# A rounding step written with more elementwise instructions: five candidates in one stage, a bitwise search in another

## The chip, the cores and the metric

The kernel runs as one program on the 8 NeuronCores of one Trainium2 chip. Each core works on half of the rows of one of four sequences; no core waits for another. The time of a run is the device time of the slowest core in microseconds (us). Lower is better.

## What is computed

One transformer layer on x of 4 x 2048 x 2048 float32: attention with 16 heads, then a feed-forward block whose inputs are rounded to whole numbers between -128 and 127. Cut to what matters:

```python
def _quant_input(x):
    s = 127.0 / jnp.clip(jnp.max(jnp.abs(x), axis=-1, keepdims=True), 1e-05, None)
    return jnp.clip(jnp.round(x * s), -128.0, 127.0) / s

x = x + attention(layernorm(x), Wq, Wk, Wv, Wo)
xq = _quant_input(layernorm(x))                 # 2048 wide
x1, x3 = jnp.split(xq @ w13.T, 2, axis=-1)      # each 5632 wide
gated = jnp.square(relu(x1)) * x3
inner = rmsnorm(gated) * norm_w
iq = _quant_input(inner)                        # 5632 wide
x = x + iq @ w2.T
```

## The kernel before, in words

Each core owns 1024 rows, in 8 blocks of 128 rows (index tc). The program is fully unrolled: every loop of the source is written out as instructions, and each engine carries out its own in order. Waits between engines are semaphores written by hand. The stages follow one another with almost no overlap:

1. Layer norm of x into lnx (lines 133 to 222).
2. Attention, head by head, TensorE most of the time (lines 249 to 433).
3. The output projection plus the residual (L484, L497). Its result x1 goes to memory.
4. **The first rounding stage**, lines 522 to 637. For each of the 8 row blocks: ScalarE makes the sums (L546, L548), VectorE the scales and the normalised rows; VectorE computes u1 = value times scale + 0.5 (L588); ScalarE casts u1 to int32 and back (L591, L593), which gives a whole number k close to u1. VectorE then finds the floor of u1 from k: for several candidates k + d it tests whether the candidate is greater than u1, adds up the 0/1 results, and subtracts (L596 to L612), which leaves minus the floor in xqt as bf16. TensorE transposes xqt (L628), VectorE copies it out of PSUM into xqfm (L636). The tiles are 128 x 2048 float32. ScalarE's first work for the next block waits for L612.
5. The first feed-forward product, 11 slices of 512 columns (L695), with the gating on ScalarE and VectorE (L710 to L734).
6. **The second rounding stage**, lines 771 to 862: the same as stage 4 for the gated rows. They are 5632 wide and are worked in two halves of 2816, so 16 halves in all (8 blocks x 2). For each: u2 on VectorE (L796), two casts on ScalarE (L800, L802, result k in fr2), the chain of candidate tests on VectorE (L807 to L835, 15 instructions, result iqtm as bf16), 22 transposes on TensorE (L850) and three copies back into the arena on VectorE (L860). The tiles u2, fr2, f6a, f6b, f6c exist once, so one half follows the other.
7. The second feed-forward product (L914) with the residual (L927, L936). The first loads of w2 (L890) wait on GpSimd's queue for the last copy of stage 6, since their space is that of stage 6's tiles.

Every VectorE instruction of the two chains is followed by `v.drain()`, an instruction that holds VectorE until what it wrote is there. In both chains an instruction is one of two kinds: `tensor_tensor` (two tiles in, one out) or `tensor_scalar` (one tile and a constant in, one out).

Of the kernel before, what the change touches and what calls it, by code (L numbers as in the profile page):

```python
# [13 lines left out]
ADD = AluOpType.add  # L14
SUB = AluOpType.subtract
MUL = AluOpType.mult
MOD = AluOpType.mod
MAXOP = AluOpType.max
ISGT = AluOpType.is_gt
EPS = 1e-5  # L20


# [10 lines left out]
def build_program(T, D, H, F):  # L33
# [53 lines left out]
    def r2(tc, k):  # L87
        return rows2[:, tc * 16 + k: tc * 16 + k + 1]

    sT = Sem(es0.enter_context(nc.semaphore("sT")))  # L90
    sV = Sem(es0.enter_context(nc.semaphore("sV")))
# [22 lines left out]
    def _(_sy):  # L114
# [3 lines left out]
        v = nc.vector  # L118
# [8 lines left out]
        g.memset(ones1f[:], 1.0)  # L127
        g.memset(epsc[:], EPS).then_inc(sG.h, 1)
        dA.inc(64)
# [62 lines left out]
        for ts in range(NTS):  # L192
# [11 lines left out]
            for c in range(DC):  # L204
                sl = (kk % 2) * 512
                if kk >= 2:
# [14 lines left out]
                                op=SUB).then_inc(sV.h, 1)  # L221
# [230 lines left out]
        for esl in range(NES):  # L452
# [11 lines left out]
            for tc in range(NBQ):  # L464
# [28 lines left out]
                if idx4 >= 2:  # L493
# [6 lines left out]
                                op=ADD).then_inc(sV.h, 1)  # L500
# [14 lines left out]
        lntmp = esP5.enter_context(nc.sbuf_tensor("lntmp", [128, D], F32))  # L515
        u1 = esP5.enter_context(nc.sbuf_tensor("u1", [128, D], F32))
        xqt = esP5.enter_context(nc.sbuf_tensor("xqt", [128, D], BF16))
        it5 = esP5.enter_context(nc.sbuf_tensor("it5", [128, D], I32))
        f5a = esP5.enter_context(nc.sbuf_tensor("f5a", [128, D], F32))
        f5b = esP5.enter_context(nc.sbuf_tensor("f5b", [128, D], F32))  # L520
        f5c = esP5.enter_context(nc.sbuf_tensor("f5c", [128, D], F32))
# [6 lines left out]
        for tc in range(NBQ):  # L528
# [14 lines left out]
            else:  # L543
# [26 lines left out]
                            op0=MUL, op1=ADD).then_inc(sV.h, 1)  # L570
# [4 lines left out]
            v.drain()  # L575
            v.tensor_scalar(r2(tc, R_MX1), r2(tc, R_MX1), EPS, None, op0=MAXOP)
            v.drain()
# [15 lines left out]
            s.copy(lntmp[:], it5[:]).then_inc(sS.h, 1)  # L593
            ev_kf = sS.inc()
            v.wait_ge(sS.h, ev_kf)
            v.tensor_scalar(f5b[:], lntmp[:], 1.0, None, op0=ADD)  # L596
            v.drain()
            v.tensor_tensor(f5c[:], f5b[:], u1[:], op=ISGT)
            v.drain()
            v.tensor_tensor(f5a[:], lntmp[:], u1[:], op=ISGT)  # L600
            v.drain()
            v.tensor_tensor(f5a[:], f5a[:], f5c[:], op=ADD)
            v.drain()
            v.tensor_scalar(f5b[:], f5b[:], -2.0, None, op0=ADD)
            v.drain()
            v.tensor_tensor(f5c[:], f5b[:], u1[:], op=ISGT)
            v.drain()
            v.tensor_tensor(f5a[:], f5a[:], f5c[:], op=ADD)
            v.drain()
            v.tensor_scalar(f5a[:], f5a[:], -1.0, None, op0=ADD)  # L610
            v.drain()
            v.tensor_tensor(xqt[:], f5a[:], lntmp[:], op=SUB).then_inc(sV.h, 1)  # L612
            ev_q1[tc] = sV.inc()
# [130 lines left out]
        for tc in range(NBQ):  # L744
# [12 lines left out]
            v.drain()  # L757
            v.tensor_scalar(r2(tc, R_TMP), r2(tc, R_TMP), EPS, None, op0=MAXOP)
            v.drain()
# [15 lines left out]
        u2 = esF65.enter_context(nc.sbuf_tensor("u2", [128, FH], F32))  # L775
        fr2 = esF65.enter_context(nc.sbuf_tensor("fr2", [128, FH], F32))
        it6 = esF65.enter_context(nc.sbuf_tensor("it6", [128, FH], I32))
        f6a = esF65.enter_context(nc.sbuf_tensor("f6a", [128, FH], F32))
        f6b = esF65.enter_context(nc.sbuf_tensor("f6b", [128, FH], F32))
        f6c = esF65.enter_context(nc.sbuf_tensor("f6c", [128, FH], F32))  # L780
        iqtm = esF65.enter_context(nc.sbuf_tensor("iqtm", [128, FH], BF16))
# [5 lines left out]
        for tc in range(NBQ):  # L787
            for fh in range(2):
                hf = tc * 2 + fh
                base6 = tc * F + fh * FH  # L790
                v.wait_ge(sV.h, ev_rows6[tc])
                if hf == 0:
                    v.wait_ge(sT.h, ffn1_T)
                    v.wait_ge(sS.h, ffn1_rms_last)
                v.drain()
                v.tensor_scalar(u2[:], arena[:, base6: base6 + FH], r2(tc, R_RSS2), 0.5,  # L796
                                op0=MUL, op1=ADD).then_inc(sV.h, 1)
                ev_u2v = sV.inc()
                s.wait_ge(sV.h, ev_u2v)
                s.copy(it6[:], u2[:])  # L800
                s.drain()
                s.copy(fr2[:], it6[:]).then_inc(sS.h, 1)  # L802
                ev_kf6 = sS.inc()
                v.wait_ge(sS.h, ev_kf6)
                if prev_hf is not None:
                    v.wait_ge(sT.h, ev_iqtr_last[prev_hf])
                v.tensor_tensor(f6a[:], fr2[:], u2[:], op=ISGT)  # L807
                v.drain()
                v.tensor_scalar(f6b[:], fr2[:], 1.0, None, op0=ADD)
                v.drain()  # L810
                v.tensor_tensor(f6c[:], f6b[:], u2[:], op=ISGT)
                v.drain()
                v.tensor_tensor(f6a[:], f6a[:], f6c[:], op=ADD)
                v.drain()
                v.tensor_scalar(f6b[:], f6b[:], 1.0, None, op0=ADD)
                v.drain()
                v.tensor_tensor(f6c[:], f6b[:], u2[:], op=ISGT)
                v.drain()
                v.tensor_tensor(f6a[:], f6a[:], f6c[:], op=ADD)
                v.drain()  # L820
                v.tensor_scalar(f6b[:], f6b[:], -3.0, None, op0=ADD)
                v.drain()
                v.tensor_tensor(f6c[:], f6b[:], u2[:], op=ISGT)
                v.drain()
                v.tensor_tensor(f6a[:], f6a[:], f6c[:], op=ADD)
                v.drain()
                v.tensor_scalar(f6b[:], f6b[:], -1.0, None, op0=ADD)
                v.drain()
                v.tensor_tensor(f6c[:], f6b[:], u2[:], op=ISGT)
                v.drain()  # L830
                v.tensor_tensor(f6a[:], f6a[:], f6c[:], op=ADD)
                v.drain()
                v.tensor_scalar(f6a[:], f6a[:], -2.0, None, op0=ADD)
                v.drain()
                v.tensor_tensor(iqtm[:], f6a[:], fr2[:], op=SUB).then_inc(sV.h, 1)  # L835
                ev_iqt[hf] = sV.inc()
                for r in range(nrt6):
                    n8 = min(8, HCH - r * 8)
                    bco = (r % 2) * 1024
                    t.wait_ge(sV.h, ev_iqt[hf])  # L840
                    if (hf, r - 2) in ev_iqe:
                        t.wait_ge(sV.h, ev_iqe[(hf, r - 2)])
                    elif prev_hf is not None and (prev_hf, r) in ev_iqe:
                        t.wait_ge(sV.h, ev_iqe[(prev_hf, r)])
                    else:
                        t.wait_ge(sV.h, ffn1_gated_last)
                    ins = None
                    for ii in range(n8):
                        c = r * 8 + ii
                        ins = t.matmul(PS[:, bco + ii * 128: bco + ii * 128 + 128],  # L850
                                       iqtm[:, c * 128:(c + 1) * 128], idp[:],
                                       start=True, stop=True)
                    ins.then_inc(sT.h, 1)
                    ev_tr = sT.inc()
                    ev_iqtr_last[hf] = ev_tr
                    v.wait_ge(sT.h, ev_tr)
                    srcap = PS[:, bco: bco + n8 * 128].rearrange("p (c w) -> p c w", w=128)
                    dsta = arena[:, base6: base6 + FH].rearrange(
                        "p (c w) -> p c w", w=128)[:, r * 8: r * 8 + n8, :]
                    v.tensor_copy(dsta, srcap).then_inc(sV.h, 1)  # L860
                    ev_iqe[(hf, r)] = sV.inc()
                prev_hf = hf
# [17 lines left out]
        for e2 in range(NES2):  # L880
# [12 lines left out]
            for tc in range(NBQ):  # L893
# [39 lines left out]
                if idx7 >= 2:  # L933
# [3 lines left out]
                                op=ADD).then_inc(sV.h, 1)  # L937
# [83 lines left out]
```

## Time and profile before

| what | us |
|---|---|
| median of the 2 timed runs | 4475.24 |
| the 2 runs | 4411.88, 4538.61 |
| the profiled execution, its own time | 4417.13 |
| its span on the slowest core (core 3) | 4415.6 |
| the spans of all 8 cores | 4393.6 to 4415.6 |

The profile gives for each engine when each instruction ran and what ended its wait. Stages are found by the start times of their lines, and the busy time of an engine within a stage by a table of windows. The granted clock is the share of TensorE's full clock (2.4 GHz) that it was given; 0.50 is 1.2 GHz.

### The profile page before, as it was taken

What the parts mean: (1) busy time and instruction counts of PE and PEld (TensorE: products, weight loads), DVE (VectorE), ACT (ScalarE), POOL (GpSimd) and SP (SyncE); (2) the same over time, 40 slices, a digit from 0 to 9 for tenths busy, and PEclk for the clock granted to TensorE, in tenths of its full rate; (3) what the DMA queues carried; (4) which work ended last, traced back from release to release, by engine and by line L of the source; (5) the groups of instructions that cost most, each with busy time, mean ns of one, the idle gap of its engine ahead of it and who ended that gap; (6) DMA issues with size and microseconds to landing.
All of it is one profiled execution on the core that took longest, in us unless ns stands there. A gap on an engine that the chain in (4) does not pass through costs nothing.

```text
span 4415.6 us, 36622 instructions; the slowest of 8 cores (4393.6 to 4415.6 us)
## 1 busy us (share of the span) xinstructions
PE 2250.5 (51%) x14000; PEld 1296.8 (29%) x14000; DVE 1574.4 (36%) x1558; ACT 634.5 (14%) x1004; POOL 113.1 (3%) x111
## 2 busy tenths in 40 slices
PE   4147877877877867100465666566600000000899
PEld 1024444444444433000222222222200000000788
DVE  2632122122122111377111111111178888887000
ACT  0011121121122110122011111211110000110000
POOL 1000000000000000000000000000000000000000
PEclk7568887887877879555787788778855555555999
DMA  7311211211311135210333222223200000001874
GB/s 105 97 57 15 29 15 15 29 15 15 29 15 15 15 55 122 81 37 10 54 54 57 39 38 38 38 39 45 32 0 0 0 0 0 0 0 14 126 125 99
DMA packets 238907, 173.87 MB, mean 39 GB/s; under 512 B 104432, under 2 KB 219120, under 8 KB 237584
## 3 DMA queue, kind: packets, MB, share of 16 engines
q0 software_dynamic: 200720, 112.79, 19.8%
q1 hardware_dynamic: 38016, 58.74, 4.6%
q8 instruction: 115, 1.88, 0.2%
q14 instruction: 56, 0.46, 0.0%
HBM read 267.39 MB, written 16.78 MB: 64 GB/s over the span
## 4 chain that ended last, share of the span: by engine, by line
PE 39%; DVE 32%; DMA 13%; ACT 8%; issue 5%; DVEq 1%; ACTq 1%; SPq 1%; POOL 0%; POOLq 0%
PE PS L695 15%; PE PS L279 13%; DMA xrl<-x1sp 5%; PE PS L421 3%; DMA xts<-xtm 3%; DVE rzrow L390 2%; PE PS L371 2%; PE PS L334 2%; DMA xsl<-xfm 2%; ACT gt L715 1%; ACT Ebuf L355 1%; DVE mxacc L727 1%; DVE arena L724 1%; DVE gt L721 1%; PE PS L396 1%
## 5 line engine op out<-in xcount | busy, mean ns | idle before, releaser
L695 PE MATMUL PS<-w13sl,xqfm 128*128 128x512 bf16 x2816 | 654.4, 397 | 431.3 <-ACT gt L734 402.8
L279 PE MATMUL PS<-lnx,wqkv_sb 128*128 128x512 bf16 x2560 | 557.5, 380 | 56.5 <-DVE lnx L219 34.3
L695 PEld LDWEIGHTS PS<-w13sl,xqfm 128*128 128x128 bf16 x2816 | 284.6, 102 | 800.9 <-issue 499.1
L850 PE MATMUL PS<-idp,iqtm 128*128 128x128 bf16 x352 | 42.6, 307 | 828.8 <-DVE iqtm L835 818.8
L721 DVE TENSOR_TENSOR gt<-gt,PS 128x512 f32<-128x512 f32 x88 | 60.4, 687 | 905.8 <-ACT gt L715 905.8
L279 PEld LDWEIGHTS PS<-lnx,wqkv_sb 128*128 128x128 bf16 x2560 | 249.9, 98 | 360.4 <-issue 63.5
L914 PE MATMUL PS<-w2sl,arena 128*128 128x256 bf16 x2816 | 310.3, 274 | 28.9 <-DMA w2sl<-w2t 28.9
L914 PEld LDWEIGHTS PS<-w2sl,arena 128*128 128x128 bf16 x2816 | 276.8, 98 | 62.4 <-issue 29.2
L850 PEld LDWEIGHTS PS<-idp,iqtm 128*128 128x128 bf16 x352 | 35.0, 140 | 836.7 <-issue 836.7
L313 DVE CAST vt<-PS 128x1024 bf16<-128x1024 f32 x32 | 37.7, 1219 | 587.7 <-PE PS L307 587.7
L355 ACT ACTIVATE Ebuf<-PS 128x512 bf16<-128x512 f32 (+1 forms) x320 | 172.4, 554 | 176.7 <-DVE PS L345 114.5
L628 PE MATMUL PS<-idp,xqt 128*128 128x128 bf16 x128 | 14.9, 309 | 310.6 <-DVE xqt L612 310.6
L334 PE MATMUL PS<-qf,kf 128*128 128x128 bf16 x1152 | 144.7, 284 | 50.6 <-ACT Ebuf L355 48.4
L710 ACT ACTIVATE rsb<-PS,rows 128x512 bf16<-128x512 f32 x88 | 59.3, 674 | 708.3 <-PE PS L695 708.3
L371 PE MATMUL PS<-Ebuf,ones_c 128*1 128x128 bf16 x1152 | 123.7, 277 | 56.5 <-ACT Ebuf L355 47.7
L484 PE MATMUL PS<-wosl,attnout 128*128 128x512 bf16 x512 | 122.6, 400 | 54.0 <-DVE stg L497 32.3
L800 ACT CAST it<-u 128x2816 int32<-128x2816 f32 x16 | 40.6, 2538 | 706.5 <-DVE u L796 706.5
L936 DVE TENSOR_TENSOR ost<-ost,xrl 128x256 f32<-128x256 f32 x64 | 27.2, 425 | 317.5 <-DMA xrl<-x1sp 277.0
L421 PE MATMUL PS<-Ebuf,vt 128*128 128x128 bf16 x1152 | 125.9, 256 | 27.2 <-DVE rzb L402 27.2
L334 PEld LDWEIGHTS PS<-qf,kf 128*128 128x128 bf16 x1152 | 96.4, 124 | 95.6 <-issue 91.4
L396 PE MATMUL PS<-rzrow,ones1f 1*128 1x512 f32 x64 | 59.9, 1089 | 117.5 <-DVE rzrow L390 117.5
L371 PEld LDWEIGHTS PS<-Ebuf,ones_c 128*1 128x1 bf16 x1152 | 91.5, 104 | 79.0 <-issue 77.3
(124 smaller groups left out, 2435.6 us busy)
## 6 DMA issues: line engine op xcount, KB each, us to landing
w13sl<-w13t POOLq DMA_DIRECT2D x22, 2048.0 KB, 16.3
wqkv_sb<-wqkv POOLq DMA_DIRECT2D x48, 512.0 KB, 10.2
w2sl<-w2t POOLq DMA_DIRECT2D x8, 2816.0 KB, 22.6
xsl<-xfm SPq DMA_DIRECT2D x64, 256.0 KB, 2.7
xbbf<-xfm POOLq DMA_DIRECT2D x16, 512.0 KB, 5.3
xts<-xtm SPq DMA_DIRECT2D x32, 256.0 KB, 4.2
wosl<-wo POOLq DMA_DIRECT2D x4, 2048.0 KB, 19.8
x1sp<-stg SPq DMA_DIRECT2D x32, 256.0 KB, 3.4
```

The source lines that it names most:

```text
L279: ins = t.matmul(PS[:, bank * 512: bank * 512 + 512], wqkv_sb[:, base + wofs + c * 128: base + wofs + c * 128 + 128], lnx[:, c * T + tsl * ...
L334: ins = t.matmul(PS[:, bank * 512 + (uu % 4) * 128: bank * 512 + (uu % 4) * 128 + 128], kf[:, i * 128:(i + 1) * 128], qf[:, j * 128:(j + 1 ...
L355: s.activation(Ebuf[:, epar + secoff(j) + u0 * 128: epar + secoff(j) + u0 * 128 + wsl * 128], PS[:, bank * 512: bank * 512 + wsl * 128], A ...
L371: ins = t.matmul(PS[0:1, 3072:3072 + 128], ones_c[:], Ebuf[:, epar + secoff(j) + uu * 128: epar + secoff(j) + uu * 128 + 128], start=(uu = ...
L390: v.reciprocal(rzrow[0:1, :], Zsb[0:1, :]).then_inc(sV.h, 1)
L396: ins = t.matmul(PS[:, 2048 + qs * 512: 2048 + qs * 512 + 512], ones1f[:], rzrow[0:1, qs * 512: qs * 512 + 512], start=True, stop=True)
L421: ins = t.matmul(PS[:, j * 512: j * 512 + 128], vt[:, i * 128:(i + 1) * 128], rhs, start=(i == 0), stop=(i == NCS - 1))
L484: ins = t.matmul(PS[:, tc * 512: tc * 512 + 512], attnout[:, c * TQ + tc * 128: c * TQ + tc * 128 + 128], wosl[:, (esl % 2) * DC * 512 + c ...
L695: ins = t.matmul(PS[:, (bank0 + tloc) * 512: (bank0 + tloc) * 512 + 512], xqfm[:, c * TQ + tc * 128: c * TQ + tc * 128 + 128], w13sl[:, sl ...
L721: v.tensor_tensor(gt2[:], gt1[:], PS[:, tloc * 512: tloc * 512 + 512], op=MUL).then_inc(sV.h, 1)
L850: ins = t.matmul(PS[:, bco + ii * 128: bco + ii * 128 + 128], iqtm[:, c * 128:(c + 1) * 128], idp[:], start=True, stop=True)
L914: ins = t.matmul(PS[:, tc * 512: tc * 512 + ES2W], arena[:, tc * F + c * 128: tc * F + c * 128 + 128], w2sl[:, (e2 % 2) * HC * ES2W + c * ...
```

## The change

Nothing changes but the VectorE instructions between the casts and the transposes of stages 4 and 6. All tiles, waits, loads and transposes stay.

In stage 4 the candidates go from three (k, k+1, k-1) to five (k, k+1, k+2, k-1, k-2). In stage 6 the five candidates are replaced by a search bit by bit: w = u2 - k + 16 is formed, then for the bits 16, 8, 4, 2, 1 it is tested whether w is at least the sum so far plus the bit, and if so the bit is added. The sum is the floor of w; minus 16, plus k, times -1 gives the result. The last instruction, which writes iqtm in bf16, is now a `tensor_scalar` instead of a `tensor_tensor`.

Stage 4, with the v.drain() lines left out (each instruction has one after it but the last):

```diff
+            v.tensor_tensor(f5a[:], lntmp[:], u1[:], op=ISGT)
             v.tensor_scalar(f5b[:], lntmp[:], 1.0, None, op0=ADD)
             v.tensor_tensor(f5c[:], f5b[:], u1[:], op=ISGT)
-            v.tensor_tensor(f5a[:], lntmp[:], u1[:], op=ISGT)
             v.tensor_tensor(f5a[:], f5a[:], f5c[:], op=ADD)
-            v.tensor_scalar(f5b[:], f5b[:], -2.0, None, op0=ADD)
+            v.tensor_scalar(f5b[:], f5b[:], 1.0, None, op0=ADD)
             v.tensor_tensor(f5c[:], f5b[:], u1[:], op=ISGT)
             v.tensor_tensor(f5a[:], f5a[:], f5c[:], op=ADD)
-            v.tensor_scalar(f5a[:], f5a[:], -1.0, None, op0=ADD)
+            v.tensor_scalar(f5b[:], f5b[:], -3.0, None, op0=ADD)
+            v.tensor_tensor(f5c[:], f5b[:], u1[:], op=ISGT)
+            v.tensor_tensor(f5a[:], f5a[:], f5c[:], op=ADD)
+            v.tensor_scalar(f5b[:], f5b[:], -1.0, None, op0=ADD)
+            v.tensor_tensor(f5c[:], f5b[:], u1[:], op=ISGT)
+            v.tensor_tensor(f5a[:], f5a[:], f5c[:], op=ADD)
+            v.tensor_scalar(f5a[:], f5a[:], -2.0, None, op0=ADD)
             v.tensor_tensor(xqt[:], f5a[:], lntmp[:], op=SUB).then_inc(sV.h, 1)
```

Stage 6, the new chain in whole:

```diff
+                v.tensor_tensor(f6a[:], u2[:], fr2[:], op=SUB)
+                v.drain()
+                v.tensor_scalar(f6a[:], f6a[:], 16.0, None, op0=ADD)
+                v.drain()
+                v.tensor_scalar(f6b[:], f6a[:], 0.0, None, op0=MUL)
+                for bbit in (16.0, 8.0, 4.0, 2.0, 1.0):
+                    v.drain()
+                    v.tensor_scalar(f6c[:], f6b[:], bbit, None, op0=ADD)
+                    v.drain()
+                    v.tensor_tensor(f6c[:], f6a[:], f6c[:], op=ISGE)
+                    v.drain()
+                    v.tensor_scalar(f6c[:], f6c[:], bbit, None, op0=MUL)
+                    v.drain()
+                    v.tensor_tensor(f6b[:], f6b[:], f6c[:], op=ADD)
                 v.drain()
+                v.tensor_scalar(f6b[:], f6b[:], -16.0, None, op0=ADD)
+                v.drain()
+                v.tensor_tensor(f6b[:], f6b[:], fr2[:], op=ADD)
+                v.drain()
+                v.tensor_scalar(iqtm[:], f6b[:], -1.0, None, op0=MUL).then_inc(sV.h, 1)
```

It takes the place of 15 instructions (L807 to L835): 5 tests `tensor_tensor(..., op=ISGT)`, 4 `tensor_tensor` additions, 5 `tensor_scalar` additions and the closing `tensor_tensor` subtraction into iqtm.

## Rows read from the trace of the kernel before

**Rows 1.** The page: busy time, the span in 40 slices, the chain by engine

```profile
PE 2250.5 (51%) x14000; PEld 1296.8 (29%) x14000; DVE 1574.4 (36%) x1558; ACT 634.5 (14%) x1004; POOL 113.1 (3%) x111
...
PE   4147877877877867100465666566600000000899
...
DVE  2632122122122111377111111111178888887000
...
PE 39%; DVE 32%; DMA 13%; ACT 8%; issue 5%; DVEq 1%; ACTq 1%; SPq 1%; POOL 0%; POOLq 0%
```

**Rows 2.** Busy time by stage: window, us, engines, granted clock, DMA share, GB/s

```profile
1831.00:2110.00 279.00, 14.34 (x125) 12.71 (x126) 208.31 (x198) 67.69 (x65) 0.00 (x0) 0.50 0.07 26
...
3237.00:4069.00 832.00, 42.59 (x352) 34.98 (x352) 703.53 (x305) 81.22 (x32) 0.00 (x0) 0.50 0.00 0
4069.00:4097.00 28.00, 0.41 (x3) 0.31 (x4) 0.00 (x0) 0.00 (x0) 4.15 (x2) 0.50 1.11 129
```

**Rows 3.** Waits from 3237 to 4110: total us, times, longest

```profile
POOL w2sl L890 <- DVE arena L860: 970.0, 1, 970.0
...
PE PS L850 <- DVE iqtm L835: 818.8, 16, 88.7
ACT it L800 <- DVE u L796: 706.5, 16, 47.1
DVE f6a L807 <- ACT fr L802: 86.7, 16, 5.8
...
PE PS L914 <- DMA w2sl<-w2t: 28.9, 1, 28.9
...
DVE f6a L831 <- issue: 0.4, 1, 0.4
```

**Rows 4.** VectorE by line, stage 4: shapes, count, busy us, mean ns, idle before

```profile
L602 DVE TENSOR_TENSOR f5a<-f5a,f5c 128x2048 f32<-128x2048 f32 x8 | 18.3, 2292 | 0.6
L600 DVE TENSOR_TENSOR f5a<-lntmp,u 128x2048 f32<-128x2048 f32 x8 | 18.3, 2292 | 0.6
...
L604 DVE TENSOR_SCALAR f5b<-f5b 128x2048 f32<-128x2048 f32 x8 | 9.8, 1226 | 0.6
```

**Rows 5.** VectorE by line, stage 6, same columns

```profile
L813 DVE TENSOR_TENSOR f6a<-f6a,f6c 128x2816 f32<-128x2816 f32 x16 | 49.5, 3092 | 1.2
L835 DVE TENSOR_TENSOR iqtm<-f6a,fr 128x2816 bf16<-128x2816 f32 x16 | 49.5, 3091 | 1.2
L823 DVE TENSOR_TENSOR f6c<-f6b,u 128x2816 f32<-128x2816 f32 x16 | 49.5, 3091 | 1.5 <-issue 0.4
...
L796 DVE TENSOR_SCALAR u<-arena,rows 128x2816 f32<-128x2816 bf16 x16 | 27.0, 1686 | 1.6
L833 DVE TENSOR_SCALAR f6a<-f6a 128x2816 f32<-128x2816 f32 x16 | 26.0, 1626 | 1.2
...
L588 DVE TENSOR_SCALAR u<-lntmp,rows 128x2048 f32<-128x2048 f32 x8 | 10.3, 1285 | 0.8
```

**Rows 6.** Timeline of stage 6, end of one half: start us, us, engine, line

```profile
3331.76 1.63 DVE L833 TENSOR_SCALAR f6a<-f6a 128x2816 f32<-128x2816 f32 x1
3333.46 3.09 DVE L835 TENSOR_TENSOR iqtm<-f6a,fr 128x2816 bf16<-128x2816 f32 x1
...
3336.81 1.86 PE L850 MATMUL PS<-idp,iqtm 128*128 128x128 bf16 x16 [48.59 <-DVE iqtm L835]
3337.92 3.23 DVE L860 CAST arena<-PS 128x1024 bf16<-128x1024 f32 x3 [1.37 <-PE PS L850]
...
3341.25 1.69 DVE L796 TENSOR_SCALAR u<-arena,rows 128x2816 f32<-128x2816 bf16 x1
```

**Rows 7.** Timeline of stage 4, end of one block

```profile
1898.25 1.23 DVE L610 TENSOR_SCALAR f5a<-f5a 128x2048 f32<-128x2048 f32 x1
1899.55 2.29 DVE L612 TENSOR_TENSOR xqt<-f5a,lntmp 128x2048 bf16<-128x2048 f32 x1
1901.93 1.91 ACT L546 ACTIVATE lntmp<-x1t 128x2048 f32<-128x2048 f32 x1 [18.22 <-DVE xqt L612]
```

**Rows 8.** Tile u: min/median/max ns, first and last start

```profile
L796 DVE TENSOR_SCALAR u<-arena,rows x16: 1685/1686/1687, 3237.2 to 4017.0; 128x2816 f32<-128x2816 bf16 x16
...
L588 DVE TENSOR_SCALAR u<-lntmp,rows x8: 1285/1285/1286, 1844.1 to 2085.1; 128x2048 f32<-128x2048 f32 x8
```

More of the change, by code:

```diff
@@ L19 @@
 ISGT = AluOpType.is_gt
+ISGE = AluOpType.is_ge
 EPS = 1e-5
@@ L595, in _ @@
             v.wait_ge(sS.h, ev_kf)
[L596 to L599, printed above, removed]
             v.tensor_tensor(f5a[:], lntmp[:], u1[:], op=ISGT)
             v.drain()
-            v.tensor_tensor(f5a[:], f5a[:], f5c[:], op=ADD)
-            v.drain()
-            v.tensor_scalar(f5b[:], f5b[:], -2.0, None, op0=ADD)
+            v.tensor_scalar(f5b[:], lntmp[:], 1.0, None, op0=ADD)
             v.drain()
@@ L609, in _ @@
             v.drain()
-            v.tensor_scalar(f5a[:], f5a[:], -1.0, None, op0=ADD)
+            v.tensor_scalar(f5b[:], f5b[:], 1.0, None, op0=ADD)
[12 more added lines that the diff above has]
+            v.drain()
+            v.tensor_tensor(f5c[:], f5b[:], u1[:], op=ISGT)
+            v.drain()
+            v.tensor_tensor(f5a[:], f5a[:], f5c[:], op=ADD)
+            v.drain()
+            v.tensor_scalar(f5a[:], f5a[:], -2.0, None, op0=ADD)
             v.drain()
@@ L806, in _ @@
                     v.wait_ge(sT.h, ev_iqtr_last[prev_hf])
-                v.tensor_tensor(f6a[:], fr2[:], u2[:], op=ISGT)
+                v.tensor_tensor(f6a[:], u2[:], fr2[:], op=SUB)
                 v.drain()
-                v.tensor_scalar(f6b[:], fr2[:], 1.0, None, op0=ADD)
+                v.tensor_scalar(f6a[:], f6a[:], 16.0, None, op0=ADD)
                 v.drain()
-                v.tensor_tensor(f6c[:], f6b[:], u2[:], op=ISGT)
+                v.tensor_scalar(f6b[:], f6a[:], 0.0, None, op0=MUL)
+                for bbit in (16.0, 8.0, 4.0, 2.0, 1.0):
+                    v.drain()
+                    v.tensor_scalar(f6c[:], f6b[:], bbit, None, op0=ADD)
+                    v.drain()
+                    v.tensor_tensor(f6c[:], f6a[:], f6c[:], op=ISGE)
+                    v.drain()
+                    v.tensor_scalar(f6c[:], f6c[:], bbit, None, op0=MUL)
+                    v.drain()
+                    v.tensor_tensor(f6b[:], f6b[:], f6c[:], op=ADD)
                 v.drain()
-                v.tensor_tensor(f6a[:], f6a[:], f6c[:], op=ADD)
+                v.tensor_scalar(f6b[:], f6b[:], -16.0, None, op0=ADD)
                 v.drain()
-                v.tensor_scalar(f6b[:], f6b[:], 1.0, None, op0=ADD)
+                v.tensor_tensor(f6b[:], f6b[:], fr2[:], op=ADD)
                 v.drain()
[L817 to L835, printed above, removed]
+                v.tensor_scalar(iqtm[:], f6b[:], -1.0, None, op0=MUL).then_inc(sV.h, 1)
                 ev_iqt[hf] = sV.inc()
```

## The prediction

> **What bounds the kernel now.** I read the page first, then the table of windows, then the waits, and last the lines and the timeline of the two stages that the change touches. The page shows TensorE busy for half of the span and VectorE for 36%, but the two do not share the span evenly [rows 1]: in slices 17 to 19 and again in slices 29 to 37 TensorE is near 0 while VectorE stands at 7 and 8 tenths. Those are the two rounding stages. In the chain of work that ended last VectorE has 32% of the span, so most of its 36% busy time sets the end.
>
> The windows give the two stages their sizes [rows 2]. Stage 4 runs from 1831 to 2110, 279 us, with VectorE busy for 208.3. Stage 6 runs from 3237 to 4069, 832 us, with VectorE busy for 703.5, ScalarE for 81.2, TensorE for 42.6 and no DMA traffic at all. The waits say who holds whom in stage 6 [rows 3]: TensorE's transposes waited 818.8 us for iqtm, the end of VectorE's chain, ScalarE's cast waited 706.5 us for u2, and VectorE itself waited 86.7 us for ScalarE's casts. The w2 load at the head of GpSimd's queue waited for the last copy of the stage, and the next product waited another 28.9 us for that load. Nothing is prepared during the stage that could absorb a longer one: every engine waits for VectorE's chain, and VectorE's own idle time is for its partners' steps (casts, transposes), once per half. The timeline shows the same in detail [rows 6]: L833, L835, transposes, copies and the next half's u2 follow one another directly. In stage 4 the picture is the same with 8 blocks: ScalarE starts the next block's sums only when L612 has ended [rows 7].
>
> **The change, stage 4.** The prices are those of the same forms in the stage: a tensor_tensor on 128x2048 takes 2.292 us, whether it compares or adds (L600, L602), a tensor_scalar with a constant 1.226 us (L604) [rows 4]. The idle time before each of them is 0.6 us for 8 instructions, 0.075 us each; that is what a drain between two of them leaves open. So a step costs 2.367 us or 1.301 us. The timeline agrees: L610 starts at 1898.25 and L612 at 1899.55, 1.30 later [rows 7].
>
> Before, the chain has 6 tensor_tensor and 3 tensor_scalar. After, it has 10 (five tests, four additions, the subtraction) and 5 (the constants 1, 1, -3, -1, -2). Added are 4 and 2 for each block: 4 x 2.367 + 2 x 1.301 = 12.07 us, and for 8 blocks 96.6 us. That the test of k itself now comes first moves nothing: it needs only what L596 needs too.
>
> **The change, stage 6.** A tensor_tensor on 128x2816 takes 3.092 us, for comparing, adding, and for subtracting into bf16 alike (L823, L813, L835); a tensor_scalar with a constant takes 1.626 us (L833) [rows 5]. With the gap of 1.2 / 16 = 0.075 us the steps are 3.167 and 1.701 us.
>
> Before: 10 tensor_tensor and 5 tensor_scalar, 10 x 3.167 + 5 x 1.701 = 40.2 us. After: the subtraction, five comparisons, five additions and the addition of k are 12 tensor_tensor; the +16, the times 0, two for each of five bits, the -16 and the times -1 are 14 tensor_scalar: 12 x 3.167 + 14 x 1.701 = 61.8 us. Added are 2 x 3.167 + 9 x 1.701 = 21.64 us for each half, for 16 halves 346.3 us.
>
> One new form has no row: a tensor_scalar that reads float32 and writes bf16, the last of the chain. Its bounds: 1.626 us (L833), or 3.091 us, what the bf16 write of L835 takes [rows 5], if the narrower output cost it the speed that tensor_scalar has over tensor_tensor. The nearest row is L796, also a tensor_scalar on tiles of two types, bf16 in and float32 out: 1.686 us. It carries 0.06 us more than L833, but so does L588 over L604 (1.285 against 1.226), with float32 on both sides and, like L796, a scale read per row; so the 0.06 belongs to the scale and mixing the types costs nothing [rows 4, 5]. I take 1.626. The other end adds 16 x 1.465 = 23.4 us. The Trainium skill (Advanced Engine Details and Errata, section 2x-2p Requirements) asks of the doubled speed only that both tensors lie in SBUF and that their dimensions be even, and names no type; by it the sum stays, by the other reading it would be 23.4 us more. No row of this trace shows the form itself. That is_ge costs what is_gt costs, and times a constant what plus a constant costs, I take from L813, L823 and L835, which differ in operation and not in time.
>
> **What hides nothing, and what follows.** The transposes already run at a granted clock of 0.50, the lower level of 1.2 GHz, in both stages [rows 2], so a longer quiet stretch ahead of each can't make them slower. The queues of GpSimd and SyncE have nothing in stage 6 but the loads that wait for its end; they all move later by the same amount, and the load of w2 still lands some 28 us behind the last copy. More instructions mean more instruction fetches: stage 6 shows three waits named issue, 0.4 us each (one is shown) [rows 3], over 15 instructions and their drains for each half; 11 more make about two more such waits and stage 4 perhaps one, together 1 us.
>
> **The sum.** The profiled execution took 4417.1 us. 4417.1 + 96.6 + 346.3 + 1 = 4861.0 us. That execution stands 5 us above the lower of the two timed runs and 58 us below their median. The added 443.9 us are 10.0% of 4417.1. By period: the u2 instructions of stage 6 start 51.99 us apart on average (3237.2 to 4017.0, 15 steps) and of stage 4 34.43 us ((2085.1 - 1844.1) / 7) [rows 8]; after, I expect 73.6 and 46.5.
>
> **The rivals.**
>
> The same sum on a slower pass. The two timed runs of before lie 126.7 us apart, so something outside of the code moves a whole execution by that much. If the time of after is read at that upper height, it is 4861 + 127 = 4988 us. For it speaks the spread, against it that the profiled execution lay at the lower one.
>
> The bf16 write at the slow rate, as above: 4861 + 23 = 4884 us. Against it speaks L796.
>
> The cost goes by the number of instructions. Then stage 6 pays for 11 more at the mean step of its old chain, 40.2 / 15 = 2.68 us: 11 x 2.68 x 16 = 472 us, and the time is 4417 + 97 + 472 = 4986 us. Against it: in the rows a tensor_scalar step costs 1.70 and not 3.17 us, and nine of the eleven are of that kind [rows 5]. The Trainium skill (VectorE: DVE Perf Modes, Rules for kernel authors) says to minimise the number of chained operations, since a drain follows each; the trace agrees in direction, but the drain leaves open only 0.075 us and the kind decides the rest.
>
> The added work is covered: it would fall into time in which VectorE waits, and the kernel would be about as fast as before. The place would be stages 4 and 6. Within 2% (88 us) it would end only if 355 of the 444 us were hidden. VectorE's idle time in the two stages is 279 - 208.3 = 70.7 and 832 - 703.5 = 128.5 us, 199 in all [rows 2], so even a perfect cover gives 4861 - 199 = 4662, still 5.5% slower; and that cover can't happen, because VectorE waits there for casts of its own u2 and for transposes of its own result [rows 3, 6]. That the added instructions are not executed is excluded too: they are written out one by one, and the program's builder joins none of the old ones (each line has its full count of 16 [rows 5]).
>
> **How the numbers follow.** The sum as made: 0.72. The slower pass: 0.18. The bf16 write at the slow rate: 0.06. By the number of instructions: 0.01. Covered: 0.01. Something unnamed: 0.02. The predicted time is 4861 us. The range goes from 4845, which leaves 16 us for the start-up and the DMA waits of single executions, to 4990, which takes in the slow write and the slower pass. A measurement of this kernel can tell about 2% from no change. Faster by over 2%: 0.01; within 2%: 0.01; slower by over 2%: 0.98.
>
> **What would show each step right or wrong.** Stage 4: five tensor_scalar lines at 1.23 us, ten tensor_tensor lines at 2.29 us, blocks 46.5 us apart, the stage 376 us long. Stage 6: 14 lines at 1.63 and 12 at 3.09 us, halves 73.6 us apart, the stage 832 + 346 = 1178 us long, VectorE idle in it for about 142 us (128.5 and 13 of gaps). The last line of the chain at 3.1 us would be the slow write. The granted clock stays at 0.50 in both stages, and the stages before, between and after keep their lengths within some microseconds. The prediction is wrong if is_ge or a multiplication by a constant has another price than its neighbours, or if any of the untouched stages moves by more than 15 us in a run comparable with the profiled one.

## The result and the profile after

The changed kernel takes 4872.6 us in the median of 11 timed runs (lowest 4859.5), against 4440.2 us for the kernel before in 10 runs beside it (lowest 4411.9). Some executions of either kernel are longer at a lower granted clock (up to 4554.0 us before; the changed kernel's first profiled one took 4981.9 us at 0.678 to 0.687), so the ratio, 1.101 with a 95% interval from 1.097 to 1.105, is that of the fast runs alone. The rows below are from the run `again`, the same changed kernel once more, at a granted clock of 0.706 to 0.709. The prediction was 4861 us, which is a ratio of 1.1005 to the profiled execution of before.

The page of the changed kernel (core 5, span 4857.6 us): busy time and the 40 slices of TensorE and VectorE, then the table of windows for stage 4, stage 6 and the wait behind it (us, TensorE, weight loads, VectorE, ScalarE, GpSimd, granted clock, DMA share, GB/s).

```profile
PE 2226.4 (46%) x14000; PEld 1285.2 (26%) x14000; DVE 2001.5 (41%) x1782; ACT 634.1 (13%) x1004; POOL 113.1 (2%) x111
...
PE   3058787878777640005565656560000000000698
...
DVE  2531212121212117881212121217889889889100
...
1823.00:2199.00 376.00, 14.57 (x127) 12.93 (x128) 301.74 (x247) 67.65 (x65) 0.00 (x0) 0.50 0.05 20
3326.00:4506.00 1180.00, 42.61 (x352) 34.99 (x352) 1037.02 (x482) 81.19 (x32) 0.00 (x0) 0.50 0.00 0
4506.00:4533.00 27.00, 0.22 (x2) 0.19 (x3) 0.00 (x0) 0.00 (x0) 4.15 (x2) 0.50 1.10 131
```

Against [rows 1, 2]: stage 4 went from 279 to 376 us, stage 6 from 832 to 1180 us, and the wait for w2 behind it from 28 to 27 us. ScalarE, TensorE and the granted clock are in both stages what they were; only VectorE has more, 93.4 us in stage 4 and 333.5 us in stage 6. The two stages together grew by 445 us, the span by 442.

VectorE's lines of stage 6, with one of each kind from stage 4 (shapes, count, busy us, mean ns, idle before):

```profile
L829 DVE TENSOR_TENSOR f6c<-f6a,f6c 128x2816 f32<-128x2816 f32 x80 | 247.3, 3092 | 6.0
L833 DVE TENSOR_TENSOR f6b<-f6b,f6c 128x2816 f32<-128x2816 f32 x80 | 247.3, 3092 | 5.9
L827 DVE TENSOR_SCALAR f6c<-f6b 128x2816 f32<-128x2816 f32 x80 | 130.2, 1627 | 7.2 <-issue 1.3
L831 DVE TENSOR_SCALAR f6c<-f6c 128x2816 f32<-128x2816 f32 x80 | 130.2, 1627 | 6.8 <-issue 0.8
L820 DVE TENSOR_TENSOR f6a<-u,fr 128x2816 f32<-128x2816 f32 x16 | 49.5, 3092 | 86.3 <-ACT fr L815 86.3
...
L839 DVE TENSOR_SCALAR iqtm<-f6b 128x2816 bf16<-128x2816 f32 x16 | 26.0, 1627 | 1.2
...
L605 DVE TENSOR_SCALAR f5b<-f5b 128x2048 f32<-128x2048 f32 x8 | 9.8, 1226 | 0.6
```

is_ge (L829) has the price of is_gt, a multiplication by a constant (L831) that of an addition, and the one form that had no row, float32 in and bf16 out with a constant (L839), has the price of the others, 1.627 us. The new chain still begins with 86.3 us of waiting for the casts, as before (86.7, [rows 3]).

The start times of the two u instructions, which give the periods, and the wait of the w2 load, which is the stage plus what came before it on GpSimd's queue:

```profile
L809 DVE TENSOR_SCALAR u<-arena,rows x16: 1685/1686/1687, 3326.4 to 4432.0; 128x2816 f32<-128x2816 bf16 x16
L589 DVE TENSOR_SCALAR u<-lntmp,rows x8: 1285/1286/1287, 1836.3 to 2161.8; 128x2048 f32<-128x2048 f32 x8
...
POOL w2sl L894 <- DVE arena L864: 1317.3, 1, 1317.3
```

Halves (the periods of L809) are (4432.0 - 3326.4) / 15 = 73.71 us apart and blocks (those of L589) (2161.8 - 1836.3) / 7 = 46.50 us, against 51.99 and 34.43 [rows 8].

### The profile page after: what moved, and what is told of

The parts are those of the page before. It is cut to its first block, busy times and chain, and to the rows that moved or that the text cites. A ratio compares the mean times of both kernels' runs of the same rounds, so it can differ in the third digit from the quotient of the medians.

```text
span 4980.3 us, 36938 instructions; the slowest of 8 cores (4929.6 to 4980.3 us)
## 1 busy us (share of the span) xinstructions
PE 2376.0 (48%) x13868; PEld 1330.7 (27%) x14000; DVE 2001.6 (40%) x1782; ACT 633.8 (13%) x1004; POOL 113.1 (2%) x111
## 4 chain that ended last, share of the span: by engine, by line
PE 43%; DVE 36%; ACT 7%; DMA 7%; issue 4%; DVEq 1%; ACTq 1%; SPq 0%; POOL 0%; POOLq 0%
PE PS L708 15%; PE PS L280 11%; PE PS L918 7%; DVE f6c L829 5%; DVE f6b L833 5%; DMA xts<-xtm 3%; PE PS L422 3%; DVE f6c L827 3%; DVE f6c L831 3%; DVE rzrow L391 2%; PE PS L335 2%; PE PS L372 2%; DMA xsl<-xfm 2%; ACT gt L728 1%; ACT Ebuf L356 1%
## 5 line engine op out<-in xcount | busy, mean ns | idle before, releaser
L708 PE MATMUL PS<-w13sl,xqfm 128*128 128x512 bf16 x2759 | 754.9, 444 | 436.2 <-ACT gt L747 402.5
L708 PEld LDWEIGHTS PS<-w13sl,xqfm 128*128 128x128 bf16 x2816 | 309.3, 110 | 881.6 <-issue 827.8
L918 PE MATMUL PS<-w2sl,arena 128*128 128x256 bf16 x2816 | 336.9, 288 | 27.4 <-DMA w2sl<-w2t 27.4
L918 PEld LDWEIGHTS PS<-w2sl,arena 128*128 128x128 bf16 x2816 | 289.8, 103 | 74.5 <-issue 27.6
L829 DVE TENSOR_TENSOR f6c<-f6a,f6c 128x2816 f32<-128x2816 f32 x80 | 247.4, 3092 | 6.0
L833 DVE TENSOR_TENSOR f6b<-f6b,f6c 128x2816 f32<-128x2816 f32 x80 | 247.3, 3092 | 6.0
L485 PE MATMUL PS<-wosl,attnout 128*128 128x512 bf16 x501 | 140.1, 448 | 41.8 <-DMA wosl<-wo 21.5
L827 DVE TENSOR_SCALAR f6c<-f6b 128x2816 f32<-128x2816 f32 x80 | 130.2, 1627 | 7.2 <-issue 1.3
```

The costliest lines, as they stand in the source:

```text
L485: ins = t.matmul(PS[:, tc * 512: tc * 512 + 512], attnout[:, c * TQ + tc * 128: c * TQ + tc * 128 + 128], wosl[:, (esl % 2) * DC * 512 + c ...
L708: ins = t.matmul(PS[:, (bank0 + tloc) * 512: (bank0 + tloc) * 512 + 512], xqfm[:, c * TQ + tc * 128: c * TQ + tc * 128 + 128], w13sl[:, sl ...
L827: v.tensor_scalar(f6c[:], f6b[:], bbit, None, op0=ADD)
L829: v.tensor_tensor(f6c[:], f6a[:], f6c[:], op=ISGE)
L833: v.tensor_tensor(f6b[:], f6b[:], f6c[:], op=ADD)
L918: ins = t.matmul(PS[:, tc * 512: tc * 512 + ES2W], arena[:, tc * F + c * 128: tc * F + c * 128 + 128], w2sl[:, (e2 % 2) * HC * ES2W + c * ...
```

## The experiments

The reason behind the prediction has three parts: the added instructions are wholly on the path that sets the end, each costs what its kind and size cost, and nothing else changes. The runs take them one by one. Ratios are to the kernel before, run on the same chip beside each.

**again**: the changed kernel itself, no edit.

> The changed kernel itself, to have its trace beside the others on one chip. Theory (the added VectorE instructions lie wholly on the path and cost what their kind costs): 4861 us, ratio to the kernel before about 1.100; stage 6 about 1178 us long, stage 4 about 376 us, every other stage as long as before. Rival (part of the 10% comes from other stages, through a lower granted clock or later transfers): stages 4 and 6 grow by clearly less than 443 us together and another stage grows.

Measured: 4864.4 us, ratio 1.0998 (1.0967 to 1.1029). The rows are those above, and here is the first feed-forward product, of the kernel before and of `again`:

```profile
L695 PE MATMUL PS<-w13sl,xqfm x2816: 379/379/634, 2139.1 to 3195.9; 128*128 128x512 bf16 x188
L708 PE MATMUL PS<-w13sl,xqfm x2816: 379/379/634, 2227.7 to 3285.1; 128*128 128x512 bf16 x188
```

The product starts 88.6 us later than before, after a stage 4 that itself began 7.8 us earlier; from its start to the first u2 it is 1098.7 us against 1098.1. From the start of the second product to the end of the span it is 324.8 us against 319.0. So stages 4 and 6 hold the difference. The 7.8 and the 5.8 us go opposite ways, and nothing in the change explains either: they compare two executions, on cores 3 and 5.

**s4_only**: the edit of stage 4 alone.

> Only stage 4 changed (five candidates), stage 6 as before. Theory: +96.6 us, so a ratio of 1.022 and a stage 4 of about 376 us with blocks 46.5 us apart. Rival (part of the added work is covered by VectorE's 70.7 us of idle time in this stage): +26 to +97 us, a ratio between 1.006 and 1.022.

Measured: ratio 1.0226 (1.0186 to 1.0266), blocks (2166.2 - 1840.7) / 7 = 46.5 us apart.

```profile
L588 DVE TENSOR_SCALAR u<-lntmp,rows x8: 1285/1286/1287, 1840.7 to 2166.2; 128x2048 f32<-128x2048 f32 x8
```

Nothing of it is covered: but for the gaps of 0.075 us between the chain's own instructions, the 70.7 us in which VectorE stands still in this stage lie before the chain starts and after it ends.

**s6_only**: the edit of stage 6 alone.

> Only stage 6 changed (the bitwise search), stage 4 as before. Theory: +347 us, a ratio of 1.079, halves 73.6 us apart. Rival (cost by the number of instructions): +472 us, a ratio of 1.107. Rival (part of it covered by the 128.5 us of idle time): +218 us, a ratio of 1.049. If the two stages don't touch each other, the excess over 1 of s4_only and of s6_only add up to that of the changed kernel.

Measured: ratio 1.0818 (1.0746 to 1.0890), median 4777.4 us, lowest 4762.3; halves (4339.2 - 3232.8) / 15 = 73.76 us apart. The price by number (1.107) and the cover (1.049) both lie outside of the ratio's interval. The excess of the two single edits, 2.26% and 8.18%, adds up to 10.4%, beside 10.0 to 10.1% for both together, which is within their intervals.

```profile
L797 DVE TENSOR_SCALAR u<-arena,rows x16: 1685/1686/1689, 3232.8 to 4339.2; 128x2816 f32<-128x2816 bf16 x16
```

**kind_swap**: as many instructions as in the changed kernel, 80 of them of the other kind; the multiplication by the bit is left out, so this kernel computes something else.

```diff
-                    v.tensor_scalar(f6c[:], f6c[:], bbit, None, op0=MUL)
+                    v.tensor_tensor(f6c[:], f6c[:], f6c[:], op=MAXOP)
```

> The changed kernel with the same number of instructions, but the tensor_scalar that multiplies each test by its bit (5 in each half, 80 in all) replaced by a tensor_tensor maximum of the tile with itself; the bits' weights are so left out of the computation. Theory (cost by kind): 80 x (3.167 - 1.701) = +117 us over the changed kernel, about 4978 us, ratio 1.127. Rival (cost by the number of instructions, each with its drain): no difference to the changed kernel, 4861 us, ratio 1.100.

Measured: ratio 1.1289 (1.1233 to 1.1346), against 1.0998 for `again`. The exchanged line and that of u2 in its trace:

```profile
L831 DVE TENSOR_TENSOR f6c<-f6c 128x2816 f32<-128x2816 f32 x80 | 247.4, 3092 | 6.7 <-issue 0.9
...
L809 DVE TENSOR_SCALAR u<-arena,rows x16: 1685/1686/1689, 3335.1 to 4550.3; 128x2816 f32<-128x2816 bf16 x16
```

(4550.3 - 3335.1) / 15 = 81.01 us between halves, 7.30 more than in `again`; 5 x (3.167 - 1.701) = 7.33 was forecast. With the number of instructions held, the kind decides, and a tensor_tensor whose two inputs are the same tile (L831) costs as much as one of two different tiles. The Trainium skill (VectorE: DVE Perf Modes, Rules for kernel authors) says for chained operations to minimise their count; here that rule alone would have given the same time for both kernels, and the runs differ by 2.9% of the kernel before.

**under_casts** and **behind_casts**: the same instruction and the same drain, added to the kernel before at two places of each half.

```diff
                 s.copy(fr2[:], it6[:]).then_inc(sS.h, 1)
                 ev_kf6 = sS.inc()
+                v.drain()                                           # under_casts
+                v.tensor_tensor(f6b[:], u2[:], u2[:], op=MUL)       # under_casts
                 v.wait_ge(sS.h, ev_kf6)
+                v.tensor_tensor(f6b[:], u2[:], u2[:], op=MUL)       # behind_casts
+                v.drain()                                           # behind_casts
```

> The kernel before with one tensor_tensor more in each of the 16 halves of stage 6, a product of u2 with itself into f6b, placed behind u2 and ahead of the wait for ScalarE's two casts, where VectorE stands still for 5.4 us. Theory (an instruction costs only what exceeds the idle time at its place): its 3.09 us and a drain fit, so 0 us, ratio 1.000, and the wait of the line behind it shrinks from 5.4 to 2.2 us. Rival (every added instruction costs its duration wherever it stands, since VectorE's total sets the end): +51 us, ratio 1.011.

> The same instruction and the same drain, placed right behind that wait. Both theories: 16 x 3.167 = +51 us, ratio 1.011. Rival (the cost is below its duration since some of it overlaps with its neighbours): less than +51 us, ratio between 1.000 and 1.011.

Measured: under_casts 0.9999 (0.9964 to 1.0033), behind_casts 1.0123 (1.0077 to 1.0169), which is +54 us for +51 forecast. The lines of under_casts, then those of behind_casts (last number of L805 and L809: VectorE's idle time before the line, in all 16 halves):

```profile
L805 DVE TENSOR_TENSOR f6b<-u 128x2816 f32<-128x2816 f32 x16 | 49.5, 3094 | 1.5
L809 DVE TENSOR_TENSOR f6a<-fr,u 128x2816 f32<-128x2816 f32 x16 | 49.5, 3093 | 35.3 <-ACT fr L802 35.3
...
L796 DVE TENSOR_SCALAR u<-arena,rows x16: 1685/1687/1687, 3228.9 to 4009.2; 128x2816 f32<-128x2816 bf16 x16
```

```profile
L805 DVE TENSOR_TENSOR f6b<-u 128x2816 f32<-128x2816 f32 x16 | 49.5, 3093 | 85.3 <-ACT fr L802 85.3
L809 DVE TENSOR_TENSOR f6a<-fr,u 128x2816 f32<-128x2816 f32 x16 | 49.5, 3093 | 2.2
...
L796 DVE TENSOR_SCALAR u<-arena,rows x16: 1685/1686/1687, 3245.4 to 4072.9; 128x2816 f32<-128x2816 bf16 x16
```

The instruction takes 49.5 us of VectorE in both. Under the casts it comes out of the wait, which falls from 86.7 to 35.3 us; behind them it is paid in full. The periods say it without the scatter of whole runs: halves are (4009.2 - 3228.9) / 15 = 52.02 us apart with the instruction under the casts and (4072.9 - 3245.4) / 15 = 55.17 behind them, against 51.99 before, so 0.03 and 3.18 us. That shows what the argument "VectorE is the bound here" leaves out: the bound of this stage is a chain through ScalarE, VectorE and TensorE, and VectorE's work is paid only where it stands in a link of that chain. The change put all of its instructions into the links.

**fused**: the changed kernel with each bit in two instructions that take two tiles and a constant.

```diff
-                    v.tensor_scalar(f6c[:], f6b[:], bbit, None, op0=ADD)
-                    v.drain()
-                    v.tensor_tensor(f6c[:], f6a[:], f6c[:], op=ISGE)
-                    v.drain()
-                    v.tensor_scalar(f6c[:], f6c[:], bbit, None, op0=MUL)
-                    v.drain()
-                    v.tensor_tensor(f6b[:], f6b[:], f6c[:], op=ADD)
+                    v.scalar_tensor_tensor(f6c[:], f6b[:], bbit, f6a[:], op0=ADD, op1=ISLE)
+                    v.drain()
+                    v.scalar_tensor_tensor(f6b[:], f6c[:], bbit, f6b[:], op0=MUL, op1=ADD)
```

> The changed kernel with the four instructions of a bit (add the bit, compare, multiply by the bit, add) written as two that take two tiles and a constant and do two operations each: (sum + bit) is_le w, and (test times bit) + sum. Same result, 160 instructions fewer. No run so far shows the price of this form. Theory (the price goes by the tiles that are read, not by the operations done on them, so 3.09 us like a tensor_tensor): a bit takes 2 x 3.167 in place of 2 x 3.167 + 2 x 1.701 us, 16 halves x 5 bits x 3.40 = -272 us, about 4592 us, ratio 1.040, and halves 56.7 us apart. Rival (two operations cost the sum of both, 4.7 us): no change to the changed kernel, 4864 us, ratio 1.100.

Measured: ratio 1.0323 (1.0234 to 1.0413), median 4624.4 us, for 1.040 forecast. This interval is the widest of all, so the price is read from the trace:

```profile
L830 DVE SCALAR_TENSOR_TENSOR f6b<-f6c,f6b 128x2816 f32<-128x2816 f32 x80 | 247.4, 3092 | 6.6 <-issue 0.9
L828 DVE SCALAR_TENSOR_TENSOR f6c<-f6b,f6a 128x2816 f32<-128x2816 f32 x80 | 247.4, 3092 | 7.0 <-issue 1.3
...
L810 DVE TENSOR_SCALAR u<-arena,rows x16: 1685/1686/1686, 3328.7 to 4178.4; 128x2816 f32<-128x2816 bf16 x16
```

Two operations in one instruction cost 3.092 us, the same as one, and halves are 56.65 us apart for 56.7 forecast. The price follows the number of tile inputs, not the arithmetic done on them. The same search, written so, gives back 16 x (73.71 - 56.65) = 273 us, about six tenths of what the change had cost.

**no_drain**: the kernel before without the drain between L807 and L809, in a single run.

```diff
                 v.tensor_tensor(f6a[:], fr2[:], u2[:], op=ISGT)
-                v.drain()
                 v.tensor_scalar(f6b[:], fr2[:], 1.0, None, op0=ADD)
```

> The kernel before without the drain between the first test of stage 6 (into f6a) and the addition that follows (from the casts' result into f6b), which do not need each other: 16 drains less. Theory (a drain leaves open 0.075 us and nothing else): the idle time before that addition falls from 1.2 us in all toward 0, its duration stays 1.63 us, the time of the kernel is the same within 2 us of its path. Rival (the drain keeps apart two instructions that could overlap by more): the start of the addition comes earlier than 3.09 us behind the start of the test.

One half in its timeline (start us, us, engine, line):

```profile
3287.98 3.09 DVE L807 TENSOR_TENSOR f6a<-fr,u 128x2816 f32<-128x2816 f32 x1 [5.40 <-ACT fr L802]
3290.99 1.62 DVE L808 TENSOR_SCALAR f6b<-fr 128x2816 f32<-128x2816 f32 x1
3292.69 3.09 DVE L810 TENSOR_TENSOR f6c<-f6b,u 128x2816 f32<-128x2816 f32 x1
```

The addition starts 3.01 us behind the test instead of 3.17, 0.08 us before the test has ended. So the gap of 0.075 is not all that a drain costs, and in this point the rival of the expectation holds: taking one away gives 0.16 us, some 2.5 us over 16 halves. A run's time (4411.3 us) can't show so little. Most drains of both chains stand between an instruction and one that reads its result; whether one of those can be taken away was not tried.

**add_const6** and **add_const**: the kernel before, with the rounding done by adding a constant, in stage 6, then in stage 4 too. Added to 12582912 (1.5 x 2^23), a float32 value loses what is behind its point, rounded.

```diff
-                v.tensor_scalar(u2[:], arena[:, base6: base6 + FH], r2(tc, R_RSS2), 0.5,
-                                op0=MUL, op1=ADD).then_inc(sV.h, 1)
... (both casts and the chain of 15 instructions)
-                v.tensor_tensor(iqtm[:], f6a[:], fr2[:], op=SUB).then_inc(sV.h, 1)
+                v.tensor_scalar(u2[:], arena[:, base6: base6 + FH], r2(tc, R_RSS2), MAGIC,
+                                op0=MUL, op1=ADD)
+                v.drain()
+                if prev_hf is not None:
+                    v.wait_ge(sT.h, ev_iqtr_last[prev_hf])
+                v.tensor_scalar(iqtm[:], u2[:], -MAGIC, -1.0, op0=ADD, op1=MUL).then_inc(sV.h, 1)
```

> Stage 6 of the kernel before with another way to round: u2 becomes value times scale plus 12582912, whose float32 sum has no digits behind the point, and one tensor_scalar (minus 12582912, times -1) writes iqtm. Both casts and the whole chain of tests go. Theory (VectorE's chain and the casts are wholly on the path): a half takes 1.69 + 0.07 + 1.63 us and the 4.69 us of transposes and copies, 8.1 us in place of 52.0, so -702 us, about 3715 us, ratio 0.841. Rival (another engine or a transfer takes over as the bound in stage 6, transposes or PSUM copies): halves clearly longer than 8.1 us, ratio above 0.85.

> The same in stage 4 too. Theory: a block is 23.36 us from the start of u1 to the end of the chain, and becomes 1.28 + 0.08 + 1.23 = 2.6 us, so another 8 x 20.8 = -166 us, about 3549 us, ratio 0.803; blocks of stage 4 13.7 us apart. Rival (ScalarE's sums or the load of x1 become the bound in stage 4): blocks longer than 13.7 us and a ratio above 0.81.

Measured: add_const 3553.7 us, ratio 0.8035 (0.7995 to 0.8076), for 3549 and 0.803 forecast. add_const6 took 3725.2 us in its fastest run, for 3715 forecast; its other three were 3772 to 3859 us, so that no ratio is given for it. The periods of u in the trace of add_const, stage 6 and stage 4:

```profile
L775 DVE TENSOR_SCALAR u<-arena,rows x16: 1685/1686/1689, 3075.5 to 3198.2; 128x2816 f32<-128x2816 bf16 x16
L589 DVE TENSOR_SCALAR u<-lntmp,rows x8: 1286/1286/1289, 1851.5 to 1946.8; 128x2048 f32<-128x2048 f32 x8
```

One half of stage 6 in the timeline of add_const:

```profile
3100.21 1.69 DVE L775 TENSOR_SCALAR u<-arena,rows 128x2816 f32<-128x2816 bf16 x1
3102.04 1.63 DVE L780 TENSOR_SCALAR iqtm<-u 128x2816 bf16<-128x2816 f32 x1
...
3103.92 1.86 PE L795 MATMUL PS<-idp,iqtm 128*128 128x128 bf16 x16 [4.87 <-DVE iqtm L780]
3105.04 3.23 DVE L805 CAST arena<-PS 128x1024 bf16<-128x1024 f32 x3 [1.37 <-PE PS L795]
...
3108.36 1.69 DVE L775 TENSOR_SCALAR u<-arena,rows 128x2816 f32<-128x2816 bf16 x1
```

A half takes 8.15 us here and 8.18 on average ((3198.2 - 3075.5) / 15), for 8.1 forecast; it was 51.99 before. No other engine took over. In stage 4 blocks start 13.6 us apart for 13.7 forecast ((1946.8 - 1851.5) / 7). Both kernels of the comparison, before and changed, are left behind by 20% and 27%.

## Why the prediction was right, point by point

**What bounds.** That the two stages are bound by one chain, VectorE's links of it above all, was read from the waits [rows 3]. under_casts and behind_casts show it: one instruction at two places costs nothing or all.

**Stage 4.** Forecast 96.6 us, blocks 46.5 us apart, the stage 376 long. Measured 46.50 and 376, and a ratio of 1.0226 for this edit alone, for 1.022.

**Stage 6.** Forecast 346.3 us, halves 73.6 us apart, the stage 1178 long, VectorE idle for about 142. Measured 73.71, 1180, and 1180 - 1037.0 = 143.0. Alone 1.0818 for 1.079, whose interval (1.0746 to 1.0890) holds the forecast.

**The form without a row.** Taken at 1.626 us by comparing L796 and L588; measured 1.627 (L839). The rival with 23 us more falls by this line. The section of the Trainium skill that the prediction names there (Advanced Engine Details and Errata, 2x-2p Requirements) has more than the two conditions told: the sequencer must have the mode enabled, and an odd dimension passes too if it is equal in both tensors. It still names no type, and L839 agrees with that.

**Instruction fetches.** Forecast about two more waits of 0.4 us in stage 6, beside three before, and perhaps one in stage 4. The lines of `again` show six in the chain of stage 6, 1.3 us in all before L827, 0.8 before L831 and 0.4 before L822: three more, 1.3 us, which is the odd 0.1 us of the period. Stage 4 has no more of them than before. That these waits are fetches the prediction took for granted. The queue of instruction transfers (q14) bears it out; in stage 6 of the kernel before, then of `again`, it moved:

```profile
q14 instruction: 5, 0.04, 0.0%
...
q14 instruction: 8, 0.07, 0.0%
```

Each wait of 0.4 us in stage 6, of either kernel, has one of these transfers within 3 us; two of the five and two of the eight came without such a wait.

**The rivals.** Price by number: kind_swap excludes it, 117 us apart at the same number. Cover: none of VectorE's idle time shrank; it is 74.3 us in stage 4 and 143.0 in stage 6, against 70.7 and 128.5. The same sum on a slower pass, 4988 us: the median is not there, though the first profiled execution came within 7 us of it (4981.9). Which of the two heights the median would take was a weighing of chances (0.72 against 0.18), and no run says what sets it.

**The sum.** 4861.0 us against a median of 4872.6 and 4864.4 for `again`. What is left, 3 to 12 us, is 0.3% and less, below what a run of the kernel before varies by (4411.9 to 4429.5 us among its lower ones). Some 7 us of it lie in the start of the sum, one execution of 4417.1 us: the runs of before that the ratio of `again` rests on average 4424.1. That the span of `again` grew by 442 us, so close to the 443.9 added, is in part luck, since the 7.8 us less ahead of stage 4 and the 5.8 us more behind stage 6 nearly cancel; the periods are the firmer measure, 8 x (46.50 - 34.43) + 16 x (73.71 - 51.99) = 444.1 us.

## What to carry to other kernels

Where a stage is one chain through several engines, an added instruction costs its full duration if it stands in the chain and nothing if it fits into its engine's wait, so the place is priced first and the kind next (the free place is shown here for one wait, that for the casts): a float32 tensor_tensor step is 3.17 us and a tensor_scalar step 1.70 us on 128x2816. A search that replaces many tests by few bits has to be counted in instructions of each kind per bit; four instructions to a bit made 26 out of 15, while two to a bit, with two operations each, made 16 (`fused`). And before a chain of tests is made shorter or longer, ask whether the arithmetic needs it at all: two instructions did the rounding here.

## What the runs showed of the hardware

- scalar_tensor_tensor, two tiles and a constant with two operations, took 3.092 us on 128x2816 float32, exactly the price of tensor_tensor with one operation (fused).
- tensor_scalar with float32 in and bf16 out took 1.627 us, as with float32 out (1.626); with bf16 in and a scale per row 1.686.
- tensor_tensor with the same tile as both inputs took 3.092 us, as with two different tiles (kind_swap).
- An explicit drain between two VectorE instructions that don't need each other (one pair, in 16 halves) costs 0.16 us, of which 0.075 shows as a gap and 0.08 is an overlap that it prevents (3.17 against 3.01 us from start to start). I had expected the gap alone.
- Each wait of 0.4 us named issue in stage 6 (three before, six in `again`) had a transfer of the instruction queue within 3 us.
